# Four-layer graph network: the sync queue waits for the first graph's x before its other loads

## The chip, the cores and the metric

The kernel runs on the 8 cores of one Trainium2 chip. Each core handles two of the 16 graphs and the cores exchange nothing. The metric is device microseconds of the slowest core; less is better.

## The reference

For 16 graphs of 512 nodes with 128 features each, four layers are applied, each on the normalized and rectified features and each added to them:

```python
h = relu(layernorm(x)); x = x + L0(h, adj, W, a)         # graph attention, one head
h = relu(layernorm(x)); x = x + L1(h, adj, W, b, a)      # graph attention, four heads
h = relu(layernorm(x)); x = x + L2(h, adj, a0..a3, bias) # pairwise products by edge kind, sigmoid
h = relu(layernorm(x)); x = x + L3(h, adj, ...)          # three rounds of messages and a GRU cell

# L0, and L1 for each head:
Wh = h @ W.T;  s1 = Wh @ a1;  s2 = Wh @ a2
e = leaky_relu(s1[:, None] + s2[None, :], 0.2);  e = where(adj == 0, -inf, e)
out = softmax(e, axis=-1) @ Wh
```

x is float32, adj is int32 with 512 x 512 entries a graph.

## The kernel before

The nodes of a graph are cut into four blocks of 128, the rows of a block lie on the 128 partitions. A graph's x is one tile of 128 x 4 x 128 floats (256 KB, named xin), its adjacency a tile of 128 x 4 x 512 integers (four blocks of 256 KB, named adj_i), and its transposed adjacency the same again (adjt_i, 1 MB in one load). The two graphs of a core have their own tiles, semaphores and PSUM banks. All weights lie in one tile, weights_sb: an early part (261 KB, the attention layers' weights) and a late part (579 KB, the gates of layer 3).

Every engine runs a list of steps written out by hand for one graph (lines 50 to 73). The lists of the two graphs are interleaved by a fixed table of turns (lines 76 to 104), and each engine works through the result strictly in order; semaphores tie the engines together. Where an engine waits for one graph, it can't go on with the other.

The steps that matter at the start:

- **SyncE (lines 285 to 304)** issues the loads. Each load raises its own semaphore by 16 when all of it has landed. Order before the change: graph 0's x, graph 0's four adjacency blocks, graph 1's x, the late weights, graph 1's four blocks, the two transposed adjacencies. Then the queue waits for the outputs and stores them.
- **ScalarE (line 507)** issues the load of the early weights on its own queue. Its first long work is the copy of graph 0's transposed features (line 403), then the logit spread (line 409), the copies of the gate products (line 387), and the exponentials (line 417, which wait for VectorE's shift of line 647 and stand in ScalarE's list behind a copy of values, line 442).
- **VectorE (lines 821 to 844)** takes, in this order: graph 0's statistics (line 588, waits for graph 0's x) and variance; the head vectors and the normalization (line 609); the logit weights (lines 556 to 567); graph 1's statistics (line 588 again, waits for graph 1's x) and variance; then graph 0's masks (line 653, one for each adjacency block), its masked maxima (line 618) and logits (line 628), with graph 1's normalization and masks in between. The first shift is line 647.
- **TensorE (lines 1057 to 1067)** runs 11 products for warming up, the head products, graph 0's transposes (line 879), the logit products (lines 889 and 937), and, after graph 0's step src0, the bias products and six gate products (line 870, which wait for the late weights, line 1064). Graph 1's transposes wait for ScalarE's copies of these.
- **GpSimd** computes the inverse roots (line 352) and small weights.

Of the kernel before, what the change touches and what calls it, by code (L numbers as in the profile page):

```python
# [120 lines left out]
def graph_layers(nc, x, adj, adj_t, weights, out):  # L121
# [18 lines left out]
    with ctx:  # L140
# [135 lines left out]
        graphs = [place(g) for g in range(G)]  # L276
# [5 lines left out]
        def rows(array, g):  # L282
            return array[bass.ds(g, 1), :, :].rearrange("o (c p) n -> p (o c) n", p=P)

        @block.sync
        def _(sp):
            def adjacency(p):
                for c, loaded in enumerate(p.adj_blocks):
                    sp.dma_start(p.adj_i[:, c, :], rows(adj, p.graph)[:, c, :]).then_inc(loaded, 16)

            sp.dma_start(graphs[0].xin[:], rows(x, 0)).then_inc(graphs[0].x_loaded, 16)
            adjacency(graphs[0])
            for p in graphs[1:]:
                sp.dma_start(p.xin[:], rows(x, p.graph)).then_inc(p.x_loaded, 16)
            sp.dma_start(weights_sb[:, EARLY:], weights[:, EARLY:]).then_inc(late_loaded, 16)
            for p in graphs[1:]:
                adjacency(p)
            for p in graphs:
                sp.dma_start(p.adjt_i[:], rows(adj_t, p.graph)).then_inc(p.adjt_loaded, 16)
            for p in graphs:  # L300
                sp.wait_ge(p.out_ready, 1)
                sp.dma_start(rows(out, p.graph), p.out_sb).then_inc(p.stored, 16)
            for p in graphs:
                sp.wait_ge(p.stored, 16)
# [794 lines left out]
```

## Time and profile before

| What | us |
|---|---|
| median of 3 runs (lowest, highest) | 176.06 (175.51, 177.21) |
| the profiled execution | 175.86 |
| its slowest span, core 3 | 174.1 |
| the other spans | 170.4 to 173.7 |
| TensorE, VectorE, ScalarE, GpSimd busy on core 3 | 134.8, 134.3, 111.6, 50.2 |

The span of a core runs from its first to its last instruction; the time of the run is that of the slowest core with what lies around it. Engines: PE is TensorE, PEld its weight load, DVE VectorE, ACT ScalarE, POOL GpSimd, SP SyncE; a "q" behind a name is the engine's queue of DMA issues. L588 is line 588 of the kernel. In the profile the tile names have lost their numbers: weights_sb is either part of the weights (the early one is issued by ACTq, the late one by SPq), and xin is the x of either graph. The arrow in brackets names what ended an engine's wait.

### The profile page before, as it was taken

Reading aid. Unit: us, or ns where it says so; the run is one execution under the profiler, and the core shown is the slowest. Engines: PE = TensorE matmul, PEld = TensorE weight load, DVE = VectorE, ACT = ScalarE, POOL = GpSimd, SP = SyncE. Lnnn points to the kernel's source line nnn. Section 1 sums busy time; section 2 is a strip of 40 time slices with the busy share of each in tenths; the row PEclk is TensorE's granted clock in tenths of the full one; section 3 lists DMA queues with packets and bytes.
Section 4 is the critical chain, followed back from the end, with each engine's and each line's share of the span. In section 5 each row is a group of like instructions: output and inputs, shape, how many; then the busy total and the mean of one; then the engine's idle time right before and its main releaser. Section 6 shows DMA issues by size and latency. Waiting matters only on the chain.

```text
span 174.1 us, 2649 instructions; the slowest of 8 cores (170.4 to 174.1 us)
## 1 busy us (share of the span) xinstructions
PE 134.8 (77%) x881; PEld 97.6 (56%) x881; DVE 134.3 (77%) x400; ACT 111.6 (64%) x235; POOL 50.2 (29%) x52
## 2 busy tenths in 40 slices
PE   6438989793948867586687678497899899999941
PEld 2035749683624635465555443492788687888830
DVE  0088997968899999999999635739977786776683
ACT  3002259998268778799999976716638665575730
POOL 2043000089899200000000499513041220221100
PEclk9965579999985899789999999969999999999996
DMA  4999910000000000000000000000000000000004
GB/s 75 224 303 308 309 66 4 0 0 2 0 0 0 2 0 4 0 0 4 0 4 0 4 4 0 0 2 4 0 0 0 0 4 0 0 0 0 2 0 121
DMA packets 4622, 6.28 MB, mean 36 GB/s; under 512 B 256, under 2 KB 2304, under 8 KB 4608
## 3 DMA queue, kind: packets, MB, share of 16 engines
q1 hardware_dynamic: 4464, 5.84, 11.4%
q10 hardware_dynamic: 144, 0.27, 1.0%
q8 instruction: 7, 0.11, 0.3%
q14 instruction: 7, 0.06, 0.1%
HBM read 5.58 MB, written 0.52 MB: 35 GB/s over the span
## 4 chain that ended last, share of the span: by engine, by line
DVE 38%; PE 37%; POOL 8%; ACT 6%; issue 5%; DMA 5%; POOLq 0%; DVEq 0%
DVE probs L628 11%; DVE probs L618 11%; DMA xin<-in_x 5%; PE bank L1010 4%; PE bank L1013 4%; PE bank L1011 4%; POOL edges L361 4%; PE bank L996 4%; PE bank L1037 3%; PE bank L1040 3%; POOL rstd L352 2%; PE bank L870 2%; PE bank L911 2%; PE bank L879 2%; PE bank L889 2%
## 5 line engine op out<-in xcount | busy, mean ns | idle before, releaser
L899 PE MATMUL bank<-ident,probs 128*128 128x128 f32 x160 | 25.4, 287 | 12.6 <-ACT probs L417 12.5
L352 POOL TENSOR_TENSOR rstd<-var_eps,power 128x4 f32<-128x4 f32 x8 | 10.5, 1311 | 74.9 <-DVE var_eps L602 74.9
L628 DVE SCALAR_TENSOR_TENSOR probs<-spread,s_lift,probs 128x512 f32<-128x512 f32 x40 | 30.4, 767 | 0.0
L417 ACT ACTIVATE probs<-probs,shift 128x512 f32<-128x512 f32 x40 | 29.0, 726 | 1.3 <-DVE shift L647 1.3
L899 PEld LDWEIGHTS bank<-ident,probs 128*128 128x128 f32 x160 | 18.1, 146 | 19.5 <-issue 9.8
L618 DVE CUSTOM_DVE_ANT_0 probs<-spread,mask 128x512 f32<-128x512 f32 x40 | 27.5, 710 | 1.7 <-ACT spread L409 1.7
L426 ACT ACTIVATE pT<-bank 128x512 f32<-128x512 f32 x40 | 23.4, 602 | 1.6 <-PE bank L899 1.5
L361 POOL TENSOR_SCALAR edges<-adj_i 128x512 fp32r<-128x512 int32 x8 | 16.6, 2099 | 0.0
L403 ACT ACTIVATE hT<-bank 128x512 f32<-128x512 f32 x8 | 4.8, 595 | 13.9 <-PE bank L879 13.9
L889 PE MATMUL bank<-hT,dst_rep 128*128 128x512 f32 x20 | 12.0, 710 | 1.4 <-ACT hT L403 1.4
L370 POOL TENSOR_TENSOR old_lo<-pT,old_hi 128x512 fp32r<-128x512 f32 x4 | 5.3, 1332 | 20.7 <-ACT old_hi L482 20.7
L996 PE MATMUL bank<-pT,probs 128*128 128x128 f32 x64 | 9.7, 311 | 2.0 <-DVE probs L772 1.9
L879 PE MATMUL bank<-ident,hn 128*128 128x128 f32 x32 | 6.4, 332 | 6.0 <-ACT hn L433 3.8
L588 DVE BATCH_NORM_STATS2 stats<-xin 128x6 f32<-128x128 f32 x16 | 4.1, 286 | 8.9 <-DMA xin<-in_x 8.8
L409 ACT ACTIVATE spread<-bank 128x512 f32<-128x512 f32 x10 | 6.0, 597 | 7.8 <-PE bank L889 7.8
L996 PEld LDWEIGHTS bank<-pT,probs 128*128 128x128 f32 x64 | 9.1, 225 | 3.2 <-DVE probs L772 3.1
L911 PE MATMUL bank<-values,pT 128*128 128x128 f32 x64 | 8.6, 281 | 2.3 <-DVE x L677 2.2
L879 PEld LDWEIGHTS bank<-ident,hn 128*128 128x128 f32 x32 | 4.3, 166 | 9.4 <-ACT hn L433 5.1
L923 PE MATMUL bank<-pT,values 128*32 128x128 f32 x256 | 9.5, 294 | 0.0
L911 PEld LDWEIGHTS bank<-values,pT 128*128 128x128 f32 x64 | 7.7, 191 | 3.0 <-DVE x L677 2.6
L463 ACT ACTIVATE probs<-bank 128x512 f32<-128x512 f32 x8 | 4.8, 596 | 6.0 <-PE bank L970 6.0
L923 PEld LDWEIGHTS bank<-pT,values 128*32 128x32 f32 x256 | 7.0, 116 | 2.2 <-issue 1.6
(148 smaller groups left out, 319.2 us busy)
## 6 DMA issues: line engine op xcount, KB each, us to landing
adj_i<-in_adj SPq DMA_DIRECT2D x8, 256.0 KB, 8.6
adjt_i<-in_adj_t SPq DMA_DIRECT2D x2, 1024.0 KB, 12.3
weights_sb<-in_weights SPq DMA_DIRECT2D x1, 579.0 KB, 9.2
xin<-in_x SPq DMA_DIRECT2D x2, 256.0 KB, 8.2
out<-pT SPq DMA_DIRECT2D x2, 256.0 KB, 2.4
weights_sb<-in_weights ACTq DMA_DIRECT2D x1, 261.0 KB, 6.6
```

The lines of the kernel that those rows point to most:

```text
L352: g.tensor_tensor(p.rstd[:], p.var_eps[:], power[:], op=ALU.pow).then_inc(p.rstd_ready, 1)
L361: g.tensor_scalar(p.edges[:, c, :], p.adj_i[:, c, :], 0.0, 1.0, ALU.is_equal, ALU.is_lt).then_inc(p.edges_ready, 1)
L417: s.activation(row, row, ACT.Exp, bias=p.shift[:, head, c:c + 1], accum_out=p.den[:, head, c:c + 1]).then_inc(p.probs_ready, 1)
L426: s.activation(p.pT[:, unit // 4 % 2, unit % 4, :], p.banks[unit % 2][:, :], ACT.Copy).then_inc(p.pT_copied, 1)
L618: last = v.tensor_tensor_reduce(out=p.probs[:, unit // 4 % 2, unit % 4, :], in0=p.spread[:, max(head - 1, 0), :], in1=mask[:, c, :], scale ...
L628: v.scalar_tensor_tensor(row, p.spread[:, max(head - 1, 0), :], p.s1_lift[:, head, c:c + 1], row, ALU.min, ALU.subtract, reverse1=True).th ...
L879: last = t.transpose(p.banks[0][:, c * P:(c + 1) * P], p.hn[:, c, :], ident[:])
L889: t.matmul(p.banks[head % 2 if head else 1][:, :], dst_rep[:, head, :], p.hT[:, :], start=True, stop=True).then_inc(p.dst_ready, 1)
L899: last = t.transpose(p.banks[unit % 2][:, j * P:(j + 1) * P], p.probs[:, unit // 4 % 2, unit % 4, j * P:(j + 1) * P], ident[:])
L911: last = t.matmul(p.banks[2 + c % 2][:, c * D:(c + 1) * D], p.pT[:, 0, c, j * P:(j + 1) * P], p.values[:, j, :], start=(j == 0), stop=(j = ...
L923: last = t.matmul(p.banks[3][part, c * P:(c + 1) * P], p.values[:, j, part], p.pT[:, (c + 1) % 2, h, j * P:(j + 1) * P], start=(j == 0), s ...
L996: last = t.matmul(p.banks[1][:, c * P:(c + 1) * P], p.sess[:, n, c * P:(c + 1) * P], p.hr[:, n, :], start=False, stop=(n == C - 1), skip_g ...
```

## The change

One instruction is added on SyncE: after issuing the load of graph 0's x the queue waits until that load has landed completely, and only then issues everything that stood behind it. The early weights, on ScalarE's queue, are not held.

```diff
             sp.dma_start(graphs[0].xin[:], rows(x, 0)).then_inc(graphs[0].x_loaded, 16)
+            sp.wait_ge(graphs[0].x_loaded, 16)
             adjacency(graphs[0])
             for p in graphs[1:]:
                 sp.dma_start(p.xin[:], rows(x, p.graph)).then_inc(p.x_loaded, 16)
```

## Rows read from the trace of the kernel before

**Rows 1.** Spans and mean granted clock of five of the cores.

```profile
core 1: 173.0 us, clock 0.945
core 2: 170.4 us, clock 0.926
core 3: 174.1 us, clock 0.912
...
core 6: 173.7 us, clock 0.912
core 7: 173.1 us, clock 0.945
```

**Rows 2.** Chain of waits, core 3: start us, us, what.

```profile
0.73 8.04 DMA xin<-in_x
...
19.18 3.85 PE bank L870 x6
```

**Rows 3.** Timeline, core 3: start us, us, engine line operation [idle before <-releaser].

```profile
8.79 0.87 DVE L588 BATCH_NORM_STATS2 stats<-xin 128x6 f32<-128x128 f32 x4 [8.79 <-DMA xin<-in_x]
...
14.52 0.86 DVE L588 BATCH_NORM_STATS2 stats<-xin 128x6 f32<-128x128 f32 x4
...
23.84 0.16 DVE L647 TENSOR_TENSOR shift<-above,below 128x4 f32<-128x4 f32 x1
...
25.82 0.71 ACT L417 ACTIVATE probs<-probs,shift 128x512 f32<-128x512 f32 x1
```

**Rows 4.** Timeline, core 7.

```profile
4.86 0.87 DVE L588 BATCH_NORM_STATS2 stats<-xin 128x6 f32<-128x128 f32 x4 [4.86 <-DMA xin<-in_x]
...
12.99 0.87 DVE L588 BATCH_NORM_STATS2 stats<-xin 128x6 f32<-128x128 f32 x4 [2.33 <-DMA xin<-in_x]
...
21.80 0.72 ACT L417 ACTIVATE probs<-probs,shift 128x512 f32<-128x512 f32 x1 [0.44 <-DVE shift L647]
```

**Rows 5.** Timeline, core 1.

```profile
5.45 0.87 DVE L588 BATCH_NORM_STATS2 stats<-xin 128x6 f32<-128x128 f32 x4 [5.45 <-DMA xin<-in_x]
...
12.46 0.87 DVE L588 BATCH_NORM_STATS2 stats<-xin 128x6 f32<-128x128 f32 x4 [1.21 <-DMA xin<-in_x]
...
21.33 0.71 ACT L417 ACTIVATE probs<-probs,shift 128x512 f32<-128x512 f32 x1
```

**Rows 6.** DMA issues of core 3, first 1.3 us: destination<-source, KB each, us to landing.

```profile
weights_sb<-in_weights ACTq DMA_DIRECT2D x1, 261.0 KB, 6.6
...
adj_i<-in_adj SPq DMA_DIRECT2D x1, 256.0 KB, 8.2
```

**Rows 7.** DMA issues of core 6, the same stretch.

```profile
weights_sb<-in_weights ACTq DMA_DIRECT2D x1, 261.0 KB, 4.7
xin<-in_x SPq DMA_DIRECT2D x1, 256.0 KB, 7.1
```

**Rows 8.** Timeline, core 6.

```profile
23.85 0.71 ACT L417 ACTIVATE probs<-probs,shift 128x512 f32<-128x512 f32 x1
```

**Rows 9.** DMA issues of core 2, the same stretch.

```profile
weights_sb<-in_weights ACTq DMA_DIRECT2D x1, 261.0 KB, 5.0
xin<-in_x SPq DMA_DIRECT2D x1, 256.0 KB, 5.4
```

**Rows 10.** DMA issues of core 7, the same stretch.

```profile
weights_sb<-in_weights ACTq DMA_DIRECT2D x1, 261.0 KB, 3.4
xin<-in_x SPq DMA_DIRECT2D x1, 256.0 KB, 4.1
```

**Rows 11.** DMA queues of core 1, 1.3 to 3.1 us: packets, MB, share.

```profile
q1 hardware_dynamic: 38, 0.02, 3.6%
```

**Rows 12.** Busy time by stage, core 3; the last figure is GB/s.

```profile
6.00:8.00 2.00, 0.21 (x1) 0.00 (x0) 0.00 (x0) 0.00 (x0) 0.00 (x0) 1.00 1.03 226
...
10.00:12.00 2.00, 0.51 (x3) 0.54 (x3) 1.69 (x11) 0.00 (x0) 1.63 (x3) 0.57 1.00 326
```

**Rows 13.** DMA issues of core 3, 2 to 7 us.

```profile
weights_sb<-in_weights SPq DMA_DIRECT2D x1, 579.0 KB, 9.2
```

## The prediction

> **What bounds the kernel now.** I read the cores first [rows 1]. The eight spans run from 170.4 to 174.1 us; core 3 is the slowest and sets the time. The profiled execution took 175.86 us, so 1.8 us lie outside the span. The sum below is made against these; the median of the runs shown, 176.06 us, stands 0.2 us above that execution. What this kernel's measurement can tell from no change is about 1%, 1.8 us: below 174.3 us is faster here, above 177.8 us is slower.
>
> Next the chain of waits of core 3, as the change sits at its start [rows 2]. Its first long piece is 8.0 us of the transfer of graph 0's x (issued at 0.73 us, landed at 8.77), and from there it runs over VectorE's statistics into TensorE, where the six gate products of line 870 begin 10.4 us after x landed. So x is on the path on this core, and nothing before it can run except the warm-up.
>
> Then I compared the same stretch on other cores, since they run the same program on the same schedule of loads. I call T the moment at which VectorE starts on graph 0's x: 8.8 us on core 3 [rows 3], 4.9 on core 7 [rows 4], 5.5 on core 1 [rows 5]. All have the four adjacency blocks queued right behind x. From issue to landing x took 8.0 us on core 3 [rows 2], 7.1 on core 6 [rows 7], 5.4 on core 2 [rows 9] and 4.1 on core 7 [rows 10]. So 4.1 us is possible with the adjacency behind it; on the slow cores 3 to 4 us are added by something that differs from core to core.
>
> Two chains start at T and meet in the first exponential of graph 0 (ScalarE, line 417). The first goes over TensorE: transposes, logits, gate products, then ScalarE's copies. On core 3 it sets the exponential, at 25.8 us, T + 17.0; VectorE's last input to it (line 647) was over at 24.0, so VectorE had 1.8 us in hand [rows 3]. The second goes over VectorE, which works in order and takes graph 1's statistics before graph 0's masks: it needs graph 1's x (line 588 again). Call D the time from T to the landing of that second x. On core 7 VectorE stood 2.3 us for it and started at 12.99 us, D = 8.1, and the exponential followed at 21.8, 8.8 us after, with a wait of 0.4 us on line 647: there VectorE's chain set it, at T + 16.9 [rows 4]. On core 1 D was 7.0 (a stand of 1.2 us), and the exponential came at T + 15.9 [rows 5]. On core 3 there was no stand, so D was at most 5.7 [rows 3]. So the two chains balance near T + 16.4, and a D above 16.4 - 8.8 = 7.6 us becomes the bound.
>
> **The change part by part.** It adds one wait on SP's queue and removes nothing. The wait itself: VectorE starts 0.02 us after x lands in the chain, so SP's waking is costed at nothing. Queued behind it on SP are 12 loads (four adjacency blocks of graph 0, graph 1's x, the late weights, four blocks of graph 1, two transposed adjacencies) and the two stores, which come 150 us later. The early weights stand on ScalarE's queue and go as before.
>
> *What it may give: an earlier T.* Bounds: nothing (T stays 8.8 on core 3), and 3.9 us (core 7's 4.9). The early weights share the engines with x and stay: they took 6.6 us on core 3 [rows 6], 4.7 on core 6 [rows 7] and 5.0 on core 2 [rows 9], issued at 0.72, and on core 2 x landed 0.4 us after them, on core 7 0.7 us [rows 9, 10]. I take x at 0.7 us after the early weights on the slow cores: T = 0.7 + 6.6 + 0.7 = 8.0 on core 3 (0.8 us gained), 0.7 + 4.7 + 0.7 = 6.1 on core 6 (1.7 us gained). On cores 1 and 7 nothing, or 0.2 us. This is an estimate: no row shows x without the adjacency behind it.
>
> *What it costs: a larger D.* Today graph 0's blocks are under way when x lands; afterwards their first byte is asked for at T. The gap: x was issued at 0.73 us, and by 3.1 us core 1's queue had moved 38 packets of its 512 rows [rows 11]. That bounds the gap by 2.4 us from above; from below only by nothing. I take 1.9, as those 38 packets need some time too. Behind the gap 5 x 256 KB = 1.3 MB must move, at 226 to 326 GB/s [rows 12], which is 4.0 to 5.8 us: D is at least 4.0. From the other side, the same data landed up to 8.1 us after x on core 7 without a gap; with 2.4 us on top D is at most 10.5. I take 8.0, above the middle, because core 7's row is the nearest: it is the one with the early T that the change is after. VectorE's chain then ends at T + 8.0 + 8.8 = T + 16.8.
>
> *What is late next.* The late weights come behind graph 1's x. On core 3 they were issued at 6.8 us and took 9.2 [rows 13], so they landed near 16.0, about 1.5 us behind graph 1's x (by 14.5) and 3 us before TensorE wanted them at T + 10.4. With D = 8.0 they land near T + 9.5: 0.9 us of cover left, and gone at D = 8.9, from where each further us delays TensorE too. Graph 0's masks come after the second x, and its first block is ahead of that in the queue; graph 1's blocks and the transposed ones are wanted later still. They cost nothing unless D grows as above.
>
> *Sum.* Core 3: the exponential moves from 25.8 to the later of 8.0 + 17.0 = 25.0 and 8.0 + 16.8 = 24.8, so 0.8 us earlier. Core 6 moves from 23.8 [rows 8] to 6.1 + 16.8 = 22.9, 0.9 us earlier. Core 1: from 21.3 to 5.3 + 16.8 = 22.1, 0.8 us later; core 7: from 21.8 to 4.9 + 16.8 = 21.7, the same. How much of that reaches the end the spans tell only roughly: core 7 has its x 3.9 us before core 3 and ends 1.0 us before it, core 2 has its x 2.6 us earlier (at 0.73 + 5.4) and ends 3.7 us earlier [rows 1, 9]; the granted clock, 0.945 on core 7 and 0.926 on core 2, does not explain the order. I pass on three quarters: core 3 174.1 - 0.6 = 173.5, core 6 173.7 - 0.7 = 173.0, core 1 173.0 + 0.6 = 173.6, core 7 173.1. The slowest core ends near 173.6 us instead of 174.1, and the time is 173.6 + 1.8 = 175.4 us. The change levels the cores rather than shortening the path.
>
> **The rivals.**
> *x is not earlier.* Every block is issued after x on the same queue. On core 3 the first block landed at about 1.2 + 8.2 = 9.4 us, behind x's 8.8 [rows 6]; on core 7 x took only 4.1 us with the same blocks behind it [rows 10]. If the blocks never hold x up, T stays and only D grows: VectorE's chain on core 3 ends at 8.8 + 8.8 + D. At D = 8.0 it is still behind TensorE's there, but core 6 goes to 7.8 + 16.8 = 24.6, 0.8 us later, which is 173.7 + 0.6 = 174.3 at its end and 176.1 us. At D = 9.0 it is 1.8 us later at the exponential, 1.3 at the end: 175.0 + 1.8 = 176.8 us. At D = 10 it is 177.6. I put this rival at 176.8. For it speaks core 7, against it that x needs 3 to 4 us more on other cores, while other data moves beside its last packets (226 GB/s from 6 to 8 us on core 3, far more than the rest of x [rows 12]). The Trainium skill (DMA: Bandwidth & Descriptors, "Queues, rings and completion order") says that on each DMA engine the descriptors are consumed in ring order, so what is queued behind x could not pass it on its own engine. By that rule the wait gains nothing; the landing order on core 3 agrees with it, but does not show whether engines that are done with x slow the others.
> *x lands at 4.9 us everywhere.* If the blocks are what holds x on the slow cores, they become like core 7, and with D at 7.6 or less nothing is given back. The slowest core is then what core 1 or 7 is now, 173.1, or with luck in the later stages core 2's 170.4 plus half the spread, 171.8: 173.6 to 174.9 us, say 174.4. Against it stand the early weights, themselves slow on core 3.
> *Slower: the restart of the queue takes over.* One mechanism: D of 10 us or more, as the gap adds to a stream that was already as late as core 7's. VectorE then stands over 4 us for graph 1's x on every core and the late weights come at T + 11.5, behind TensorE's T + 10.4. Core 1 has little T to gain: at D = 10.3 its exponential comes at 5.3 + 10.3 + 8.8 = 24.4 instead of 21.3, 3.1 us later. Where all of it reaches the end, that is 173.0 + 3.1 + 1.8 = 177.9 us. It turns slower by more than 1% from D = 10.2.
>
> **How the numbers follow.** The forecast (x earlier by 1 to 2 us on the slow cores, given back by the second x) gets 0.43, 175.4 us, its own range 174.6 to 176.4 (D of 7 to 9). x not earlier 0.28, x at 4.9 everywhere 0.17, the restart 0.12. Faster by over 1% needs the lower part of the third case: 0.10. Slower by over 1%: most of the last case and the far end of the first rival, 0.16. The rest, 0.74, is within 1%. The range from 174.2 to 177.5 takes in the first rival up to nearly D = 10 and leaves out a tenth on either side.
>
> **What would show it.** The wait on x in VectorE's row of line 588 on cores 0, 3, 5 and 6 tells T: 6 to 8 us if the forecast holds, 7.8 to 8.8 if the first rival does, 4.9 if the second. Graph 1's row of line 588 less T tells D. A wait on the late weights ahead of line 870 shows D over 8.9. The prediction is wrong if D is over 10, if T falls below 5.5 on all cores, or if the ends do not follow the starts, because the clock or a later wait decides them.

## The result, and the profile after

The changed kernel took 177.75 us (median of 13 runs) against 176.09 us of the kernel before on the same chip (13 runs): a ratio of 1.0075, with an interval of 1.0048 to 1.0102. That is a small loss, under 1% but clear of no change. Ratios, here and below, come from the undisturbed executions alone (of the thirteen one, at 181.28 us, is left out), so they are not quite the quotient of the medians. The forecast was 175.4 us and its range ended at 177.5. The profiled execution took 177.43 us, its slowest span 175.7, so 1.7 us lie outside the span.

One line was added, so every later line number of the kernel after is one higher: line 588 is now 589, 417 is 418, 647 is 648, 870 is 871.

The spans and mean granted clocks of the kernel after, to set beside [rows 1]:

```profile
core 1: 174.3 us, clock 0.918
core 2: 172.3 us, clock 0.915
core 3: 173.1 us, clock 0.917
...
core 5: 175.7 us, clock 0.910
...
core 7: 175.0 us, clock 0.920
```

Core 3, the slowest before, ends 1.0 us earlier. Core 7 ends 1.9 us later, and core 5 has become the slowest. Over all cores the mean span rose from 172.6 to 173.8 us.

The chain of waits of core 5, the kernel after (start us, us, what), answers to [rows 2]:

```profile
0.73 4.47 DMA xin<-in_x
...
5.21 0.34 SPq L289
...
7.01 8.99 DMA xin<-in_x
...
16.03 0.88 DVE stats L589 x4
...
24.74 0.07 DVE shift L648
...
35.53 0.81 ACT probs L418 x2
...
37.57 2.95 DVE alive L668
```

The first x has shrunk to 4.5 us (it took 8.0 on core 3 before, 7.4 on core 5), as the change means it to. But a second piece of the same name now stands in the chain, 9.0 us long: graph 1's x, which waited on SyncE until 7.0 us. Between the two, the chain runs through the issues of the four adjacency blocks, about 0.45 us each. From the second x the chain stays on VectorE until the exponentials of graph 1 begin at 35.5 us; the first exponential of graph 0 is not on it. Nor was it before. There, on core 3, the chain went on from the gate products of [rows 2] to graph 1's transposes, which wait for ScalarE's copies of these, and reached graph 1's exponentials over TensorE:

```profile
23.60 0.80 PE bank L879 x4
...
33.95 0.81 ACT probs L417 x2
...
38.01 2.78 DVE alive L667
```

So VectorE has taken TensorE's place in the chain, on this core and on all others but core 0. (Before, VectorE had the chain on cores 1 and 7 alone.)

Timelines of the kernel after (start us, us, engine, line, operation, idle before and releaser). Core 3, for [rows 3]:

```profile
5.42 0.88 DVE L589 BATCH_NORM_STATS2 stats<-xin 128x6 f32<-128x128 f32 x4 [5.42 <-DMA xin<-in_x]
...
15.41 0.87 DVE L589 BATCH_NORM_STATS2 stats<-xin 128x6 f32<-128x128 f32 x4 [4.19 <-DMA xin<-in_x]
17.16 4.21 PE L871 MATMUL bank<-weights_sb 128*128 128x384 f32 x6 [1.36 <-DMA weights_sb<-in_weights]
...
24.23 0.72 ACT L418 ACTIVATE probs<-probs,shift 128x512 f32<-128x512 f32 x1
```

Core 7, for [rows 4]:

```profile
4.66 0.87 DVE L589 BATCH_NORM_STATS2 stats<-xin 128x6 f32<-128x128 f32 x4 [4.66 <-DMA xin<-in_x]
15.12 0.87 DVE L589 BATCH_NORM_STATS2 stats<-xin 128x6 f32<-128x128 f32 x4 [5.01 <-DMA xin<-in_x]
17.28 3.81 PE L871 MATMUL bank<-weights_sb 128*128 128x384 f32 x6 [3.02 <-DMA weights_sb<-in_weights]
...
23.94 0.72 ACT L418 ACTIVATE probs<-probs,shift 128x512 f32<-128x512 f32 x1
```

On core 3 T fell by 3.4 us, and VectorE now stands 4.2 us for the second x where it stood none. On core 7 T had little to gain (4.86 to 4.66), the second x came 2.1 us later, and the exponential with it. TensorE waits on the late weights on both, which it did on no core in the profile before. The page of core 5 sums the two stands (line, engine, operation, operands, count, busy and mean ns, idle before and its releaser):

```profile
L589 DVE BATCH_NORM_STATS2 stats<-xin 128x6 f32<-128x128 f32 x16 | 4.2, 291 | 10.3 <-DMA xin<-in_x 10.2
```

Of these 10.2 us, 5.2 are T and 5.0 the stand for the second x.

All eight cores (us; T as in the prediction, "second" is VectorE's start on graph 1's x, "exp" the first exponential):

| core | T before, after | second before, after | exp before, after |
|---|---|---|---|
| 0 | 8.46, 5.16 | 14.86, 14.70 | 24.73, 23.91 |
| 1 | 5.45, 4.61 | 12.46, 14.26 | 21.33, 23.08 |
| 2 | 6.18, 4.45 | 11.95, 14.05 | 22.29, 22.86 |
| 3 | 8.79, 5.42 | 14.52, 15.41 | 25.82, 24.23 |
| 4 | 5.21, 4.89 | 12.54, 15.15 | 21.87, 24.15 |
| 5 | 8.18, 5.22 | 14.60, 16.03 | 24.61, 24.85 |
| 6 | 7.85, 5.18 | 14.18, 15.22 | 23.85, 24.06 |
| 7 | 4.86, 4.66 | 12.99, 15.12 | 21.80, 23.94 |
| mean | 6.87, 4.95 | 13.51, 14.99 | 23.29, 23.89 |

Graph 0's x is 1.9 us earlier in the mean, graph 1's x 1.5 us later. The difference of the two, D, grew from 6.6 us (where cores 2 and 3, with no stand, give only an upper bound) to 10.0.

How far the second x decides shows in VectorE's first step behind graph 1's exponentials (line 667, now 668). After the change it starts 21.5 us after the second x on all eight cores. Before, it did so on cores 1, 4 and 7 (D of 7.0 and more), and 21.9 to 23.5 us after it on the others, where TensorE's chain came later. In the mean it moved from 35.6 to 36.5 us.

Why D grew is in the DMA view, cut to the stretch from T to the second x. Its columns are the queue, packets, MB, and the time of its packets as a share of 16 engines. Core 0 of the kernel before (8.46 to 14.86 us):

```profile
q1 hardware_dynamic: 1273, 1.92, 98.0%
```

The same for core 0 of the kernel after (5.16 to 14.70 us):

```profile
q1 hardware_dynamic: 1329, 2.01, 77.1%
```

Before, the engines were busy in 98.0% of 6.40 us: 0.1 us idle. After, in 77.1% of 9.54 us: 2.2 us idle. So of 3.1 us more, 2.1 are idle engines and 1.1 more work. By the same reckoning the idle part is 1.6 to 2.4 us on the eight cores after, 2.1 in the mean, against 0.4 before. The MB column says something more. From T to the second x 1.31 MB had to move, the four blocks and that x; 2.01 MB did, and 2.45 on core 5. So much that stood behind the second x on the queue moved before its last part had landed.

Where the idle part lies is in the busy time by stage, core 5, kernel after (the last three figures are granted clock, DMA share and GB/s):

```profile
5.00:6.00 1.00, 0.23 (x2) 0.00 (x0) 0.78 (x4) 0.00 (x0) 0.00 (x0) 1.00 0.00 0
6.00:7.00 1.00, 0.00 (x0) 0.00 (x0) 0.87 (x9) 0.00 (x0) 0.21 (x1) 1.00 0.55 68
7.00:8.00 1.00, 0.09 (x1) 0.12 (x1) 0.78 (x5) 0.00 (x0) 1.00 (x2) 0.75 0.77 281
...
10.00:11.00 1.00, 0.31 (x3) 0.03 (x1) 1.00 (x5) 0.60 (x1) 0.29 (x2) 0.50 0.89 181
```

From the landing of x (5.20 us) nothing moves for about 1 us, and little up to 7.

### The profile page after: what moved, and what is told of

It is laid out like the page before. It is cut to its first block, busy times and chain, and to the rows that moved or that the text cites. A ratio compares the mean times of both kernels' runs of the same rounds, so it can differ in the third digit from the quotient of the medians.

```text
span 175.7 us, 2649 instructions; the slowest of 8 cores (172.3 to 175.7 us)
## 1 busy us (share of the span) xinstructions
PE 134.2 (76%) x881; PEld 97.3 (55%) x881; DVE 134.5 (77%) x400; ACT 112.0 (64%) x235; POOL 50.5 (29%) x52
## 3 DMA queue, kind: packets, MB, share of 16 engines
q1 hardware_dynamic: 4464, 5.84, 10.8%
## 4 chain that ended last, share of the span: by engine, by line
DVE 36%; PE 27%; ACT 20%; DMA 8%; issue 4%; POOL 2%; SPq 1%; DVEq 0%
DVE probs L619 10%; ACT probs L418 9%; DMA xin<-in_x 8%; DVE probs L629 7%; ACT pT L427 5%; PE bank L1011 4%; PE bank L1014 4%; PE bank L1012 4%; PE bank L997 3%; PE bank L1038 2%; PE bank L1041 2%; PE bank L912 2%; DVE stats L589 2%; PE bank L1055 2%; ACT hn L434 2%
## 5 line engine op out<-in xcount | busy, mean ns | idle before, releaser
L353 POOL TENSOR_TENSOR rstd<-var_eps,power 128x4 f32<-128x4 f32 x8 | 10.7, 1340 | 75.9 <-DVE var_eps L603 75.9
L912 PE MATMUL bank<-values,pT 128*128 128x128 f32 x64 | 10.0, 311 | 3.1 <-DVE x L678 2.4
L890 PE MATMUL bank<-hT,dst_rep 128*128 128x512 f32 x20 | 11.0, 661 | 1.4 <-ACT hT L404 1.4
L589 DVE BATCH_NORM_STATS2 stats<-xin 128x6 f32<-128x128 f32 x16 | 4.2, 291 | 10.3 <-DMA xin<-in_x 10.2
L912 PEld LDWEIGHTS bank<-values,pT 128*128 128x128 f32 x64 | 9.0, 220 | 4.0 <-DVE x L678 3.7
L997 PE MATMUL bank<-pT,probs 128*128 128x128 f32 x64 | 9.1, 299 | 2.0 <-DVE probs L773 1.9
L997 PEld LDWEIGHTS bank<-pT,probs 128*128 128x128 f32 x64 | 8.5, 212 | 3.2 <-DVE probs L773 3.1
L971 PE MATMUL bank<-pT,hT 128*128 128x512 f32 x16 | 8.6, 666 | 0.0
## 6 DMA issues: line engine op xcount, KB each, us to landing
weights_sb<-in_weights SPq DMA_DIRECT2D x1, 579.0 KB, 10.5
```

What stands on the lines that cost most here:

```text
L353: g.tensor_tensor(p.rstd[:], p.var_eps[:], power[:], op=ALU.pow).then_inc(p.rstd_ready, 1)
L890: t.matmul(p.banks[head % 2 if head else 1][:, :], dst_rep[:, head, :], p.hT[:, :], start=True, stop=True).then_inc(p.dst_ready, 1)
L912: last = t.matmul(p.banks[2 + c % 2][:, c * D:(c + 1) * D], p.pT[:, 0, c, j * P:(j + 1) * P], p.values[:, j, :], start=(j == 0), stop=(j = ...
L997: last = t.matmul(p.banks[1][:, c * P:(c + 1) * P], p.sess[:, n, c * P:(c + 1) * P], p.hr[:, n, :], start=False, stop=(n == C - 1), skip_g ...
```

## The experiments

Three theories stood at first. **A**: the second x sets the first exponential, 8.8 us after it lands, and the drained queue makes it late. **A2**: what costs is that the late weights come late to TensorE. **B**: the front is not what decides; the ends follow the clock or later waits. The diffs are against the kernel after, but for the second (against the run ahead of it) and the last (against the kernel before). Ratios are against runs of the kernel before made beside each group: its median was 176.09 us for the first four, 176.30 for the next and 176.97 for the last. Times of the front are from one profile each.

**Graph 1's x ahead of the wait.** Its load goes out before the queue waits, the drain stays.

```diff
+            for p in graphs[1:]:
+                sp.dma_start(p.xin[:], rows(x, p.graph)).then_inc(p.x_loaded, 16)
             sp.wait_ge(graphs[0].x_loaded, 16)
             adjacency(graphs[0])
-            for p in graphs[1:]:
-                sp.dma_start(p.xin[:], rows(x, p.graph)).then_inc(p.x_loaded, 16)
```

> The wait stays, but graph 1's x is issued ahead of it, right behind graph 0's x. Theory A (in the changed kernel the loss is graph 1's x and the late weights, which come 9.4 to 10.8 us and about 11.5 us after graph 0's x because the queue was drained): graph 0's x lands at 4.5 to 6 us as in the changed kernel, graph 1's x about 1 us later, VectorE does not stand for it, the first exponential comes at T + 16.4, 21 to 22.5 us on every core, and the time is 174 to 175 us, below both kernels. Theory B (the second x does not matter, the ends are decided by the granted clock and by waits after 25 us): the stand on the second x goes, but the time stays near the changed kernel's 177.7 us.

174.87 us, ratio 0.9920 (0.9892 to 0.9948). VectorE stands for the second x on no core and the first exponential comes at 20.5 to 25.0, 22.4 in the mean; that is a wider spread than expected, as T is 4.7 to 6.8 here. The loss has become a gain with the wait still there. For A.

**The same without the wait**: graph 0's x, graph 1's x, the blocks, the late weights.

```diff
-            sp.wait_ge(graphs[0].x_loaded, 16)
```

> No wait at all; only the order is changed: x of graph 0, x of graph 1, then the adjacency. Theory A: VectorE has no stand on the second x on any core; whether T stays at 7.8 to 8.8 us on half of the cores tells whether any traffic behind x holds it up (then T is spread as in the kernel before and the time is 175 to 176 us) or whether it needs the adjacency blocks right behind it (then T is 4.5 to 5.5 us everywhere and the time is 174 to 175 us). Theory B: 176 us as before, as the order of loads does not reach the end.

175.14 us, ratio 0.9934 (0.9904 to 0.9964), not told apart from the run above. T is 4.7 to 7.2. So, once graph 1's x is out of the way, the wait is worth nothing that can be measured.

**The late weights first after the wait**, then the blocks, then graph 1's x. This parts A from A2.

```diff
             sp.wait_ge(graphs[0].x_loaded, 16)
+            sp.dma_start(weights_sb[:, EARLY:], weights[:, EARLY:]).then_inc(late_loaded, 16)
             adjacency(graphs[0])
             for p in graphs[1:]:
                 sp.dma_start(p.xin[:], rows(x, p.graph)).then_inc(p.x_loaded, 16)
-            sp.dma_start(weights_sb[:, EARLY:], weights[:, EARLY:]).then_inc(late_loaded, 16)
```

> The wait stays; behind it the late weights go first, then the four adjacency blocks, then graph 1's x. Theory A with the second x as the bound: TensorE no longer waits for the late weights, but graph 1's x comes 1.7 us later still, D near 11.5 us, the first exponential at T + 20.3, and the time is 178.5 to 179.5 us. Theory A2 (the late weights are what costs, as TensorE waited 1.4 to 3.0 us for them and its clock fell): the time falls below the changed kernel's, to 176 to 177 us. Theory B: 177.7 us.

181.53 us, ratio 1.0311 (1.0256 to 1.0365), 2 to 3 us more than expected. Timeline of its core 4:

```profile
5.16 0.87 DVE L589 BATCH_NORM_STATS2 stats<-xin 128x6 f32<-128x128 f32 x4 [5.16 <-DMA xin<-in_x]
...
15.33 3.07 PE L871 MATMUL bank<-weights_sb 128*128 128x384 f32 x6
...
18.03 0.87 DVE L589 BATCH_NORM_STATS2 stats<-xin 128x6 f32<-128x128 f32 x4 [7.07 <-DMA xin<-in_x]
...
26.84 0.72 ACT L418 ACTIVATE probs<-probs,shift 128x512 f32<-128x512 f32 x1 [0.50 <-DVE shift L648]
```

TensorE no longer waits for the late weights, yet the exponential is later than in the kernel after: it comes 8.8 us after the second x on all eight cores, with a wait on VectorE's shift. A2 falls as the main cause.

**Two waits**: the queue drains once more after the first block.

```diff
             sp.wait_ge(graphs[0].x_loaded, 16)
-            adjacency(graphs[0])
+            p = graphs[0]
+            sp.dma_start(p.adj_i[:, 0, :], rows(adj, 0)[:, 0, :]).then_inc(p.adj0_loaded, 16)
+            sp.wait_ge(p.adj0_loaded, 16)
+            for c in range(1, C):
+                sp.dma_start(p.adj_i[:, c, :], rows(adj, 0)[:, c, :]).then_inc(p.adj_blocks[c], 16)
```

> A dose: after the wait for x the queue issues one adjacency block, waits for that too, and only then issues the other three, graph 1's x and the rest. Theory A: a second drain of 2 to 3 us, D near 12.3 us, the first exponential 2 to 2.7 us later than in the changed kernel, the time 179 to 180.5 us. Theory B: 177.7 us.

178.72 us, ratio 1.0145 (1.0083 to 1.0207), a little under the expected; with four executions the interval still overlaps that of the kernel after. D is 9.4 to 12.1, 11.0 in the mean, where 12.3 was expected. The DMA view of its core 3 from T (4.62) to the second x (15.07):

```profile
q1 hardware_dynamic: 1270, 1.93, 70.0%
```

Of 10.45 us 3.1 are idle. Over the cores the idle part is 3.0 to 4.4 us, 3.7 in the mean: 1.6 us more for the second drain, beside 1.7 more (from 0.4 to 2.1) for the first. The first exponential comes 1.3 us later than in the kernel after.

**Graph 1's x first after the wait.** The wait is exactly that of the kernel after; only the order behind it changes.

```diff
             sp.wait_ge(graphs[0].x_loaded, 16)
-            adjacency(graphs[0])
             for p in graphs[1:]:
                 sp.dma_start(p.xin[:], rows(x, p.graph)).then_inc(p.x_loaded, 16)
+            adjacency(graphs[0])
```

> The wait stays and nothing is issued ahead of it; only graph 1's x is moved to the first place behind the wait, ahead of the adjacency blocks. It keeps the whole drain and takes away the late second x. Theory A: T 4.4 to 5.5 us as in the changed kernel, D near 3.5 us, no stand on the second x, first block still in time (wanted at T + 7); the late weights still land near T + 11.5 and TensorE waits 1.5 to 3 us for them, so the first exponential comes at T + 17.5 to 18.5, 22.5 to 23.5 us, and the time is 175 to 176 us. If the drain itself costs what was lost, by the late weights or by the clock, the time stays at 177.5 to 178 us.

174.89 us, ratio 0.9932 (0.9902 to 0.9962). Timeline of its core 3:

```profile
4.57 0.88 DVE L589 BATCH_NORM_STATS2 stats<-xin 128x6 f32<-128x128 f32 x4 [4.57 <-DMA xin<-in_x]
9.95 0.86 DVE L589 BATCH_NORM_STATS2 stats<-xin 128x6 f32<-128x128 f32 x4
14.98 4.21 PE L871 MATMUL bank<-weights_sb 128*128 128x384 f32 x6 [0.64 <-DMA weights_sb<-in_weights]
...
22.08 0.71 ACT L418 ACTIVATE probs<-probs,shift 128x512 f32<-128x512 f32 x1
```

T is 4.5 to 5.7 on all cores and no core stands for the second x. The late weights are still waited for, up to 0.8 us. So with the wait kept and the second x early nothing of the loss is left: the drain harms only by what it makes late.

**An earlier wait**, for the early weights instead of x, so that the queue drains for a shorter time.

```diff
-            sp.wait_ge(graphs[0].x_loaded, 16)
+            sp.wait_ge(early_loaded, 16)
```

> A smaller dose: the queue waits for the early weights instead of for x; in the changed kernel these landed 0.7 to 1.0 us before x. Theory A: T 4.5 to 5.5 us, the second x 0.7 to 1 us earlier than in the changed kernel, D near 9.0, the first exponential 0.7 us earlier, time 176.5 to 177.2 us. If only whether there is a drain matters and not its length, 177.7 us.

177.39 us, ratio 1.0049 (1.0002 to 1.0096). T is 4.6 to 5.6, D 8.0 to 9.1, the idle part 1.1 us in the mean: half the drain, and D smaller by 1.6 us than in the kernel after. The exponentials (22.7 in the mean) are 0.6 us earlier than before, and so is the last row of line 677 (42.9 against 43.5), but from there to the end it takes 0.8 us longer. Why is not explained, and the profile was one of the two faster of five executions. The second x, at 13.5 us, comes just when it did before. The ratio is not told apart from that of the kernel after.

**Both graph 1's x and the late weights ahead of the wait.**

```diff
+            for p in graphs[1:]:
+                sp.dma_start(p.xin[:], rows(x, p.graph)).then_inc(p.x_loaded, 16)
+            sp.dma_start(weights_sb[:, EARLY:], weights[:, EARLY:]).then_inc(late_loaded, 16)
             sp.wait_ge(graphs[0].x_loaded, 16)
             adjacency(graphs[0])
-            for p in graphs[1:]:
-                sp.dma_start(p.xin[:], rows(x, p.graph)).then_inc(p.x_loaded, 16)
-            sp.dma_start(weights_sb[:, EARLY:], weights[:, EARLY:]).then_inc(late_loaded, 16)
```

> Graph 1's x and the late weights are issued ahead of the wait, only the adjacency blocks stand behind it. Neither VectorE nor TensorE waits for a load they waited for in the changed kernel; graph 0's blocks come behind 0.84 MB more. Theory A: the first block lands at T + 4 to 5, still ahead of its mask at T + 7, so the time is that of the first experiment, 174 to 175.5 us, as long as T stays below 7 us. If traffic behind x holds it up whatever it is, T is 6 to 8 us on half of the cores and the time is 175.5 to 176.5 us.

175.76 us against 176.30, ratio 0.9979 (0.9950 to 1.0007): no gain that can be told. Its front is as early as in the run above with graph 1's x first after the wait (exponentials 21.3 to 23.75, 22.3 in the mean), in a profile of the fastest of its ten executions. T is 6.3 to 6.9 on four cores, as the second case expected, but the run above with graph 1's x early and no wait has 5.9 to 7.2 on four cores too, and gains. Averaged over the cores it does gain: in the median execution the mean of the eight spans is 171.7 us, against 172.6 before and 171.8 in the run with graph 1's x first after the wait. The slowest of the eight gains less, 174.0 against 174.5 and 173.1. Why the cores end further apart here stays open.

**The kernel before once more**, to see whether the slow cores are always the same.

> The kernel before, profiled again, for the spread of T. If the adjacency blocks right behind x are what holds it up, T is again over 6 us on three or more cores; if the first profile was an accident, T is 4.5 to 5.5 us on nearly all.

176.2 us. T was 5.05, 7.75, 7.93, 5.00, 5.09, 8.38, 4.81, 7.95 on cores 0 to 7: again four cores over 7.7, but 1, 2, 5 and 7 where it had been 0, 3, 5 and 6. So it does not go with a core's number. Both times it is one of each two neighbours (0 and 1, 2 and 3, and so on).

**Graph 1's x later, with no wait at all**, against the kernel before: the late weights go ahead of it.

```diff
             adjacency(graphs[0])
+            sp.dma_start(weights_sb[:, EARLY:], weights[:, EARLY:]).then_inc(late_loaded, 16)
             for p in graphs[1:]:
                 sp.dma_start(p.xin[:], rows(x, p.graph)).then_inc(p.x_loaded, 16)
-            sp.dma_start(weights_sb[:, EARLY:], weights[:, EARLY:]).then_inc(late_loaded, 16)
```

> No wait; in the kernel before only graph 1's x and the late weights change places, so that the second x comes later without any drain of the queue. Theory A (the second x sets the first exponential once D is over 7.6 us): D grows from 5.7-8.1 to 7.5-10 us, T keeps its spread of 4.8 to 8.8, VectorE stands for the second x on every core, the first exponential follows 8.8 us after it, 1 to 2 us later than before, and the time is 177 to 178 us, that of the changed kernel or more, though there is no drain. If the drain (a queue that stands empty, the clock that falls) is what costs, the time stays at 176 us.

179.05 us against 176.97, ratio 1.0106 (1.0074 to 1.0139). Timeline of its core 1:

```profile
8.11 0.88 DVE L588 BATCH_NORM_STATS2 stats<-xin 128x6 f32<-128x128 f32 x4 [8.11 <-DMA xin<-in_x]
...
16.46 0.87 DVE L588 BATCH_NORM_STATS2 stats<-xin 128x6 f32<-128x128 f32 x4 [2.54 <-DMA xin<-in_x]
...
25.28 0.72 ACT L417 ACTIVATE probs<-probs,shift 128x512 f32<-128x512 f32 x1 [0.17 <-DVE shift L647]
```

Its DMA view from T to the second x, core 1:

```profile
q1 hardware_dynamic: 1566, 2.53, 97.0%
```

No drain, engines busy throughout (92 to 99% over the cores), TensorE waits for no late weights, and the loss is there again: the second x is late, this time by more data ahead of it, and the exponential comes 8.8 us after it on seven of eight cores. This is A without the wait.

The runs in one view (means over the eight cores of one profile each):

| order on SyncE behind graph 0's x | ratio | T | second | exp | span |
|---|---|---|---|---|---|
| before: blocks, x1, late | 1 | 6.9 | 13.5 | 23.3 | 172.6 |
| after: wait, blocks, x1, late | 1.0075 | 5.0 | 15.0 | 23.9 | 173.8 |
| x1, wait, blocks, late | 0.9920 | 5.6 | 11.1 | 22.4 | 171.2 |
| x1, blocks, late | 0.9934 | 5.7 | 11.4 | 22.3 | 171.4 |
| wait, late, blocks, x1 | 1.0311 | 5.1 | 16.4 | 25.2 | 176.4 |
| wait, block, wait, blocks, x1, late | 1.0145 | 5.1 | 16.1 | 25.2 | 174.4 |
| wait, x1, blocks, late | 0.9932 | 5.2 | 10.7 | 22.6 | 171.2 |
| wait for early weights, blocks, x1, late | 1.0049 | 5.1 | 13.5 | 22.7 | 172.8 |
| x1, late, wait, blocks | 0.9979 | 5.7 | 11.3 | 22.3 | 171.4 |
| blocks, late, x1 | 1.0106 | 6.8 | 15.5 | 24.4 | 174.9 |

The later the second x and the first exponential, the later the ends, in the main. Two runs stand out. The run with the earlier wait ends with the kernel before although its exponential is earlier. The run with two waits ends 2 us before that with the late weights first, at the same mean exponential; 1.4 us of this is there by the last row of line 677 (45.1 against 46.4 us).

B falls as the main cause of the loss: from that row to the end the cores take 129.1 us in the mean before and 129.3 after, while the row itself comes 1.0 us later (43.5 to 44.5). But this rest runs from 127.8 to 130.6 us on single cores of both kernels, so which core ends last is partly chance. On core 5, the slowest after the change, 1.1 of its 2.5 us arose ahead of that row and 1.4 behind it.

The three orders with graph 1's x in front of all else but the wait are faster than the kernel before by 0.7 to 0.8%, and than the kernel after by about 1.4 to 1.5%; the fourth, with the late weights in front too, is not told apart from the kernel before.

## Why the prediction was wrong, step by step

**What bounds the kernel**: right in its two chains, not in where they meet. The 8.8 us from second x to first exponential held: after the change it was 8.8 on cores 1, 2, 3, 5, 6 and 7, and 9.0 and 9.2 on 4 and 0, where VectorE's shift was over 0.2 and 0.4 us earlier, so that TensorE's chain, late by its wait on the late weights, came last. But the chains of waits meet 8 to 11 us later, at graph 1's exponentials, where VectorE's chain decided on cores 0 and 4 too. Judged by VectorE's step behind these, the point from which its chain decides is lower than D = 7.6: in the two profiles of the kernel before the step starts 21.5 us after the second x on every core with D of 6.75 and more, and later than that on every core with less.

**"What it may give: an earlier T"**: right in sign, too small. It took 8.0 on core 3 and 6.1 on core 6; measured were 5.42 and 5.18. What failed is that the early weights were held at their old 6.6 us [rows 6] and 4.7 us [rows 7]. They took 4.0 and 3.8 after the change: what the wait holds back had held them up too. The 0.7 us from their landing to x, also taken, was right: 0.72 + 4.0 + 0.7 = 5.42 on core 3. T came out as in the rival "x lands at 4.9 us everywhere" (4.45 to 5.42). The waking of SyncE, costed at nothing, took 0.01 us in the chain.

**"What it costs: a larger D"**: this is the step that failed. It took D = 8.0, "above the middle, because core 7's row is the nearest"; measured were 9.5 to 10.8, 10.0 in the mean. The gap itself, taken at 1.9 us, was right: the idle part is 2.1 us in the mean. But the 8.1 us of core 7 contain hardly any of it: there the engines worked 7.5 us (92.7%), not much less than after the change (7.4 to 8.6 us). The step's own two terms, 8.1 + 1.9, make 10.0. The prediction put a gap on top of core 7's row only for its upper bound (10.5, which core 5 passed) and let that row stand for the value as if the gap were inside. Its lower bound of 4.0 counted 1.3 MB to move, where 2.0 to 2.45 MB did.

**"What is late next"**: right in kind. The cover of the late weights was said to be gone from D = 8.9; D was over that on all eight cores and TensorE waited 1.4 to 3.0 us. But the point itself was set too high: in the run with the earlier wait TensorE waited up to 1.7 us at D of 8.0 to 9.1. It mattered little beside the second x, as the run with the late weights first showed: no such wait, and 181.5 us.

**The sum**: 175.4 us instead of 177.75, on the wrong side of no change, though within the 1% that was given 0.74. With D at 10.0 and all else as it stands, it gives core 1 an exponential at 5.3 + 10.0 + 8.8 = 24.1, 2.8 us later; three quarters of that on 173.0 is 175.1, and the time 176.9 us. So D accounts for 1.5 of the 2.35 us that were missed. The error in T went the other way, but on the cores with a late x; it gave little to cores 1 and 7, whose ends are now the latest but for core 5's.

Up to the exponential the mechanism was right: with the measured T and D the formula gives core 3 5.42 + 9.99 + 8.8 = 24.2 (measured 24.23) and core 7 4.66 + 10.46 + 8.8 = 23.9 (23.94). "Three quarters" passed on to the end was too little: the mean exponential came 0.6 us later, but graph 1's step behind its exponentials 0.9, the last row of line 677 (678 after) 1.0 and the mean span 1.1 us. The rest of the miss lies in this and in the scatter of the ends, and is not explained core by core. "The change levels the cores" came true for the exponentials, at a worse level: 21.3 to 25.8 became 22.9 to 24.9. The ends stayed as far apart, 170.4 to 174.1 before and 172.3 to 175.7 after.

**What would show it**: two of its own signs of being wrong came. T fell below 5.5 on all eight cores, and D was over 10 on cores 4 to 7 and 10.0 in the mean.

**The rivals.** "x is not earlier" (0.28) fell: T fell on all cores. Its inference from the Trainium skill (DMA: Bandwidth & Descriptors, "Queues, rings and completion order"), that the wait gains nothing because descriptors are taken in ring order on each engine, did not hold: T fell from 8.8 to 5.4 on core 3. The same sentence of that section goes on that a later descriptor may finish its write before an earlier one, which the inference left out. The order on one engine is not refuted, but it did not protect x. "x lands at 4.9 us everywhere" (0.17) had T right and the return wrong. "The restart of the queue takes over" (0.12) came nearest: it asked for D of 10 us or more and gave 177.9 for 10.3; measured were 10.0 and 177.75, with core 5 the slowest and not core 1, which it worked through (its exponential at 23.1 and not 24.4); that the times agree this closely is partly luck. What the prediction did not consider is that the second and the fourth case go together: the queue that is held back for a clean T is the one that makes the second x late.

## What to carry to other kernels

Holding a queue back to favour its first load is paid by the load that is wanted next: before adding a wait, find the second consumer on the critical engine and count the restart (here 2 us of idle engines) on top of what its load took, not inside it. Where two small loads are wanted early, putting both ahead of the large ones gave the gain here (0.7%) with no wait at all. When a nearest row lacks a term that the change adds, add the term to it.

## What the runs showed of the hardware that was not expected

Loads queued behind an urgent one on the same queue delay it, on about half of the cores, and other ones each time. With the blocks directly behind x, in three profiles, T was 4.7 to 8.8 us; in the four kernels whose queue waits for x itself before anything else, 4.45 to 6.1 on all 32 cores. The DMA view of the kernel before, core 3, from 0 to T (8.79 us):

```profile
q1 hardware_dynamic: 955, 1.05, 51.6%
```

By the time that x (0.26 MB) had landed, 1.05 MB had moved on SyncE's queue; in the kernel after it was 0.26 MB on every core. The late cores follow a pattern. In each of these three profiles (the kernel before, twice, and the last run) exactly one of each two neighbours, 0 and 1, 2 and 3, 4 and 5, 6 and 7, has T over 7.7 us, while the other has 4.7 to 6.3: twelve pairs of twelve. In the three runs with graph 1's x directly behind graph 0's it is again one of each pair, with 5.9 to 7.2 against 4.7 to 5.1. A core's own queue alone would hardly choose one of each pair, so the pattern points at the neighbour's loads. No run here tests that, as all cores run the same program, and what decides which of the two is late is not shown.

The other side of the same thing: a load can be overtaken far. In the kernel after 2.0 to 2.45 MB moved between T and the landing of the second x, with 1.31 MB up to and including it. The Trainium skill (DMA: Bandwidth & Descriptors, "Two DMAs through the same engine are not ordered") says that nothing orders transfers across the 16 engines; these rows agree.

A drained queue restarts slowly: 0, 68, 281 and 342 GB/s in the four microseconds from 5 to 9 us on core 5, where x landed at 5.20. The first 256 KB load issued into it, graph 1's x in the run that has it first after the wait, took 3.2 to 4.8 us over the eight cores, with the blocks issued right behind it.
